# TensorE transposes of an attention stage written as fp32 products with the identity

## What was changed

Each `pe.transpose(out, data, identity)` of the attention stage becomes `pe.matmul(out, data, identity, start=True, stop=True)`, most of them through a new helper `turn`. Operands, shapes, order and semaphores stay as they were, and so does the number of instructions. Transposes in other stages are not touched.

```diff
+        def turn(pe, out, src, unit):
+
+            return pe.matmul(out, src, unit, start=True, stop=True)
+
...
-                    mm = pe.transpose(out[0:HD, c * TC:(c + 1) * TC], xhat[:, c, k * HD:(k + 1) * HD], ident[0:TC, 0:TC])
+                    mm = turn(pe, out[0:HD, c * TC:(c + 1) * TC], xhat[:, c, k * HD:(k + 1) * HD], ident[0:TC, 0:TC])
...
-                mm = pe.transpose(Tb[0:TC, e * TC:(e + 1) * TC], P[u % 3][:, e, TC:KW], ident[0:TC, 0:TC])
+                mm = pe.matmul(Tb[0:TC, e * TC:(e + 1) * TC], P[u % 3][:, e, TC:KW], ident[0:TC, 0:TC],
+                               start=True, stop=True)
             if c:
                 for e in range(2):
-                    mm = pe.transpose(Tb[0:TC, KW + e * WB:KW + (e + 1) * WB], P[u % 3][0:WB, e, 0:TC], ident[0:WB, 0:WB])
+                    mm = pe.matmul(Tb[0:TC, KW + e * WB:KW + (e + 1) * WB], P[u % 3][0:WB, e, 0:TC], ident[0:WB, 0:WB],
+                                   start=True, stop=True)
...
-                mm = pe.transpose(out[0:TC, r * 128:(r + 1) * 128], O[n][:, r * TC:(r + 1) * TC], ident[:])
+                mm = turn(pe, out[0:TC, r * 128:(r + 1) * 128], O[n][:, r * TC:(r + 1) * TC], ident[:])
...
-                    mm = pe.transpose(out[0:TC, c * D + k * HD:c * D + (k + 1) * HD], k2T[p][:, k, c * TC:(c + 1) * TC],
+                    mm = turn(pe, out[0:TC, c * D + k * HD:c * D + (k + 1) * HD], k2T[p][:, k, c * TC:(c + 1) * TC],
                                       ident[0:HD, 0:HD])
```

More of the change, by code:

```diff
@@ L761, in transpose_o @@
                 for c in range(NC):
-                    mm = pe.transpose(out[0:HD, c * TC:(c + 1) * TC],
+                    mm = turn(pe, out[0:HD, c * TC:(c + 1) * TC],
                                       src[:, c, k * NG:(k + 1) * NG, :].rearrange("p h e -> p (h e)"),
@@ L824, in transpose_so @@
                 for c in range(NC):
-                    mm = pe.transpose(out[0:HD, c * TC:(c + 1) * TC], soL[:, c, k * HD:(k + 1) * HD], ident[0:TC, 0:TC])
+                    mm = turn(pe, out[0:HD, c * TC:(c + 1) * TC], soL[:, c, k * HD:(k + 1) * HD], ident[0:TC, 0:TC])
                 mm.then_inc(B_full, 1)
@@ L878, in transpose_h @@
                 for c in range(NC):
-                    mm = pe.transpose(out[0:HD, c * TC:(c + 1) * TC], X2[:, c, k * HD:(k + 1) * HD], ident[0:TC, 0:TC])
+                    mm = turn(pe, out[0:HD, c * TC:(c + 1) * TC], X2[:, c, k * HD:(k + 1) * HD], ident[0:TC, 0:TC])
                 mm.then_inc(B_full, 1)
```

## The program it belongs to

```python
H, E, WINDOW = 12, 16, 64
xn = _ln(x, ln1_g, ln1_b)
qkv = (xn @ attn_qkv_w + attn_qkv_b).reshape(B, L, 3, H, E)
...
scores = jnp.where(mask, -10000.0, jnp.einsum('bhqe,bhke->bhqk', q, k) * scale)
ao = jnp.einsum('bhqk,bhke->bhqe', jax.nn.softmax(scores, axis=-1), v)
ao = ao @ attn_proj_w + attn_proj_b
...
q2 = jax.nn.elu(q2) + (1.0 + 0.0001)
k2 = jax.nn.elu(k2) + (1.0 + 0.0001)
num = jnp.einsum('blhe,blhef->blhf', q2 * scale, jnp.cumsum(kv, axis=1))
so = (num / den).reshape(B, L, D) @ ssm_out_w + ssm_out_b
so = _ln(so, ssm_ln_g, ssm_ln_b)
x2 = x + (ao + so) @ out_w + out_b
h = _ln(x2, lnm_g, lnm_b)
```

## The kernel as it stood

| | before |
|---|---|
| median of 3 runs | 3692.9 us |
| lowest and highest | 3670.31 and 3701.17 us |
| profiled execution, its own time | 3681.31 us |
| its span | 3679.6 us |
| mean granted TensorE clock over the span | 0.783 |
| TensorE matmul, busy | 2941.1 us, 80% |
| VectorE, busy | 1635.1 us, 44% |
| ScalarE, busy | 1170.1 us, 32% |
| GpSimd, busy | 1039.2 us, 28% |

### Its profile

One profiled execution on the slowest core, in us unless ns is written; L12 is line 12 of the kernel. 1 busy time (PEld: TensorE's weight loads), 2 busy tenths in 40 slices (PEclk: granted clock), 3 DMA queues, 4 the chain that ended last, 5 costly groups with the idle time before them and its releaser, 6 DMA issues. The chain is left out here.

```text
span 3679.6 us, 60340 instructions
## 1 busy us (share of the span) xinstructions
PE 2941.1 (80%) x16617; PEld 2153.6 (59%) x16617; DVE 1635.1 (44%) x4704; ACT 1170.1 (32%) x2964; POOL 1039.2 (28%) x1132
## 2 busy tenths in 40 slices
PE   2788888888888889799526579987999747999977
PEld 1555555555555556588513358875666545677755
DVE  3455454555455454200751124436666461344433
ACT  1334333333333334222201136661212122344421
POOL 1111111111111111000127731227665127221156
PEclk9677666666666676799556679998999857999988
DMA  4655455555555454200112223332111212111123
GB/s 103 126 103 103 94 96 97 93 101 96 97 96 97 92 100 70 48 19 15 65 46 65 64 78 113 113 102 56 39 42 33 46 52 63 45 47 48 48 56 92
DMA packets 247958, 272.05 MB, mean 74 GB/s; under 512 B 63058, under 2 KB 230205, under 8 KB 244629
## 3 DMA queue, kind: packets, MB, share of 16 engines
q1 hardware_dynamic: 220118, 221.80, 28.6%
q0 software_dynamic: 27648, 47.90, 4.6%
HBM read 161.66 MB, written 107.84 MB: 73 GB/s over the span
## 5 line engine op out<-in xcount | busy, mean ns | idle before, releaser
L340 POOL TENSOR_TENSOR a_rstd<-a_bna,a_half 108x3 f32<-108x3 f32 x64 | 54.3, 854 | 839.1 <-DVE a_bna L329 839.1
L581 DVE TENSOR_REDUCE a_nmax<-a_S 108x2 f32<-108x342 f32 (+1 forms) x288 | 132.8, 465 | 280.2 <-PE a_S L569 273.3
L589 ACT ACTIVATE a_P<-a_S,a_nmax 108x171 f32<-108x171 f32 (+1 forms) x576 | 191.4, 386 | 174.4 <-DVE a_nmax L581 171.9
L611 ACT COPY a_PT<-a_T 108x342 f32<-108x342 f32 (+1 forms) x288 | 117.5, 408 | 325.4 <-PE a_T L601 294.5
L2004 POOL DMA_INDIRECT h_rows<-e_ys,h_pst x192 | 196.6, 1024 | 57.5 <-issue 56.5
L1566 POOL DMA_INDIRECT e_xs<-e0s_xst,e0s_pst x192 | 189.4, 986 | 64.3 <-issue 64.3
L441 PE MATMUL a_A<-a_xnT,a_w_qk 96*96 96x324 f32 x512 | 193.4, 533 | 9.2 <-DVE a_kT L466 7.0
L566 PE MATMUL a_S<-a_window,a_identb 108*108 108x342 bf16 (+1 forms) x288 | 123.8, 430 | 62.8 <-issue 30.0
L492 POOL TENSOR_TENSOR a_parts<-a_residue,a_parts 96x648 bf16<-96x648 f32 x64 | 90.3, 1410 | 262.8 <-ACT a_parts L485 262.8
L1782 POOL COPY e1x_w2b<-e_w 128x576 f32 x88 | 71.8, 816 | 306.7 <-PE e1x_y L1822 291.9
L347 DVE TENSOR_REDUCE a_pooled<-a_xin 84x14 f32<-84x896 f32 x128 | 136.6, 1072 | 28.2 <-DMA a_xin<-x 28.2
(11 more groups left out here) (384 smaller groups left out, 7162.3 us busy)
## 6 DMA issues: line engine op xcount, KB each, us to landing
a_stack<-a_parts_dram SPq DMA_DIRECT2D x384, 121.5 KB, 5.0
a_xin<-x SPq DMA_DIRECT2D x32, 1176.0 KB
a_parts_dram<-a_parts SPq DMA_DIRECT2D x64, 364.5 KB, 3.8
e_xs<-a_zeros SPq DMA_DIRECT2D x16, 1062.0 KB, 10.6
e0x_xb<-e_xs SPq DMA_DIRECT2D x177, 96.0 KB, 1.9
e_ys<-e0x_yo SPq DMA_DIRECT2D x177, 96.0 KB, 1.6
e_xs<-a_zeros SPq DMA_DIRECT2D x16, 528.0 KB, 11.4
e1x_xb<-e_xs SPq DMA_DIRECT2D x88, 96.0 KB, 1.9
```

The costliest lines, as they stand in the source:

```text
L581: dve.tensor_reduce(nmax[:, u % 3, :], Sb[u % 2][0:TC, 0:2 * w].rearrange("p (e k) -> p e k", e=2), AX.X, ALU.max, negate=True).then_inc(n ...
L589: ins = act.activation(P[u % 3][:, e, KW - w:KW], Sb[u % 2][0:TC, e * w:(e + 1) * w], ACT.Exp, bias=nmax[:, u % 3, e:e + 1])
```

## Timing with the edit

The edit cost 3.3% of the run time.

The changed kernel took 3800.6 us (median of 4 runs, 3793.2 to 3828.4) against 3681.6 us: a ratio of 1.033, 95% interval 1.025 to 1.041. It is slower.

A forecast was written before the change was run, and what follows sets the result against it. It took TensorE, nearly always at work in the attention stage at a low clock, as the bound. About zero direct cost and two thirds of some 190 us gained, 125 us, made about 3570 us, range 3430 to 3720.

The forecast's parts named there:

- direct cost: Attention-stage transposes made products: no instruction removed, 0.185 us per 108 columns as transpose against 0.184 as fp32 product, so about zero.
- The prediction's reading: TensorE's dense attention stretch: transposes do not count as clock activity and hold it at 1.2 GHz; products would count, allowing 2.4.
- The named way to slower: Attention stage: about 112 short products for each of 16 elements, 0.065 us dearer each, 117 us or 3810 us; slower had 0.15.
- The expected gain: Dense attention stretch: 35 us shrinks to about 23, 12 us for each of 16 elements, some 190 us, two thirds counted, 125.

## Afterwards

### Why the prediction was wrong

The prediction said faster, 3570 us, from a direct cost of about zero and a higher clock in the 35 us of each sequence in which TensorE hardly rests. The kernel became 119 us slower.

**The main cause: a block turned by an fp32 product with the identity costs TensorE two weight loads and two matmuls, where a transpose takes one of each.** TensorE executed 18409 matmuls instead of 16617, and its busy time for one sequence grew from 77.2 to 88.0 us. It was already idle only 14.0 us of a sequence's 91.2; 4.7 us of the added 10.7 went into that idle time and 6.0 us made the sequence longer (97.2 us). Issuing each transpose twice, with no product at all, cost 2.1% by itself; bf16 products of one load and one matmul in place of the transposes cost nothing (ratio 1.001).

**The step that failed: "The change removes no instruction ... So the direct cost should be about zero."** It compared matmuls by column, 0.185 us for a transpose of 108 columns and 0.184 us for 108 columns of "eight true fp32 products of 324 columns". Those eight were four products of two matmuls each. The page of the kernel before already said so: the query and key projections have 8 x 2 products in each of 16 sequences, 256 in all, and their group is marked x512, while the softmax transposes of 108 columns, 36 in each sequence, are marked x576, once each. As products, the same 576 are marked x1152, the last row:

```profile
L441 PE MATMUL a_A<-a_xnT,a_w_qk 96*96 96x324 f32 x512 | 193.4, 533 | 9.2 <-DVE a_kT L466 7.0
L598 PE MATMUL a_T<-a_ident,a_P 108*108 108x108 f32 x576 | 141.8, 341 | 0.9 <-ACT a_PT L611 0.6
...
L602 PE MATMUL a_T<-a_ident,a_P 108*108 108x108 f32 x1152 | 210.5, 317 | 5.3 <-ACT a_PT L617 2.4
```

Counting calls against the page's count would have doubled the price. The Trainium skill, "Perfetto Trace Analysis", section "Transposes", asks for the transpose operation instead of a standard matmul. The runs agree: here it is worth 3.3%.

**A second, smaller cost was not seen at all: short products do not get cheaper with fewer columns.** At the lower clock a matmul of a 63-column product block takes 0.23 us, as long as one of 108 columns (0.22); with each transpose issued twice it was 0.15 and 0.22 us. That is 0.16 us more for each of the 24 such blocks of a sequence, at most some 60 us in all by an estimate at the lower clock, and it fits the loss that the doubling leaves over: 119 us for the products against 74 for the doubled transposes, each beside its own kernel before, with intervals that just overlap. With the streams cut to 32 columns a matmul still took 0.19 to 0.21 us, so the stream does not set it. The weight loads of a group kept their 0.84 and 0.79 us when it was cut; that they set the pace is argued from that, since no run changed them.

**The clock rose, but not for the reason given.** It went from 0.66 to 0.73 between 300 and 1400 us. The prediction's reading was that transposes do not count as activity for the clock and products do. It is refuted: doubled transposes alone brought 0.74, and products of one pass 0.65. The Trainium skill's page "TensorE: Matmul & The Clock Gate", section "Part 4: PE-mode transpose", says that transposes do not bring up the higher clock as other matmuls do; by it the added transposes should have left the mean clock near 0.66, and the measurement decides against it here, for fp32 transposes. What lifted it is open. The higher clock paid part of the cost back: with the softmax weights alone as products the clock stayed at 0.66 and the kernel lost 3.1%, about as much as with 52 more blocks a sequence turned that way at 0.73 (3.3%). The changed kernel's own sequences show it too. Two of them, with the same work, took 101.4 us at a clock of 0.66 and 85.5 us at 0.88 (window; length; busy time and instructions of PE, weight loads, DVE, ACT, POOL; clock, DMA share, GB/s):

```profile
530.10:631.50 101.40, 96.12 (x619) 74.88 (x618) 47.65 (x130) 33.96 (x85) 14.71 (x12) 0.66 0.50 91
348.80:434.30 85.50, 75.06 (x620) 57.82 (x619) 47.45 (x130) 33.79 (x85) 14.71 (x12) 0.88 0.54 101
```

At 0.66 the kernel before needed 91.2 us for a sequence on average, so by an estimate the products cost some 10 us a sequence at a like clock, of which the mean of 97.2 us still shows 6.

**The named way to slower had the sign and nearly the time by a wrong sum.** The prediction named one way to lose: short products with wide weights cost 0.25 us each, 0.065 us more than a transpose, which with no gain of clock gave 3810 us. That 0.25 us was again the price of one of two matmuls. Measured at the lower clock a block cost 0.195 us (108 columns) and 0.265 us (63 columns) more, of which the clock and the idle time gave most back, so that the nearness to 3800.6 us is luck.

**The expected gain itself was smaller than thought.** The 35 us around the start of a sequence's query projections, in which TensorE is nearly always at work at the lower clock, were to shrink to 23, 12 us for each sequence and some 190 us in all. The kernel before needed 91.2 us for a sequence on average. Its shortest, of 13 in the trace, took 85.4 us, the shortest of the changed kernel 85.5, and of the one-pass products 85.3; in none of the seven kernels was one under 84.4 us, though the clock in these short ones ranged from 0.68 to 0.88. So these runs leave about 6 us a sequence to be gained, an estimate of 93 us in all; what keeps a sequence from being shorter was not traced. Taking work from TensorE gave nothing either: the one-pass products took 45 us of it in 1100 us (ratio 1.001), while TensorE's waits for VectorE's normalised input and ScalarE's softmax grew from 23.5 to 49.1 us and the granted clock over the span fell slightly (0.770 to 0.777 in ten runs, against 0.782 to 0.791 in thirteen of before). Added TensorE work showed in the time, removed work did not.

### What to carry to other kernels

Before pricing an operation by instructions of the same shape, count how many instructions the profile shows for each call in the code: an fp32 product appears here as two loads and two matmuls, a transpose of fp32 data as one. Turn fp32 data with the transpose operation, above all in blocks of few columns. And a higher granted clock for the kernel as a whole is not yet a gain: here it rose together with work that cost more than it gave.

### What was not expected of the hardware

- The parts do not add up in the profiled executions, though the ratios' intervals would allow it, and the clock differs between them: products for the softmax weights alone cost 3.1% at 0.66, for the others alone 1.5% at 0.71, for all 3.3% at 0.73.
- Streaming 32 columns instead of 108 or 63 made the kernel slower, 3841.1 us against 3800.6 in its own comparison with before (1.048 against 1.033): each matmul became only 0.01 to 0.03 us shorter, and the granted clock fell from 0.73 to 0.68. TensorE was busy for 1001.6 of 1100 us there, the most of all kernels, so there the highest busy share went with a lower clock than the changed kernel's.
- One block of 108 columns took 0.445 us as a product at the lower clock, 0.245 at the higher, and 0.25 as a transpose at the lower. The Trainium skill, "FP8 and Floating Point Precision", section "TensorE Precision Notes", says that true fp32 takes four passes; an estimate by it, taking a column a cycle, is 4 x 108 columns at 1.2 GHz, 0.36 us. The trace agrees within a group, where matmuls start 0.18 us apart, 0.36 us for a block's two; the rest of the 0.445 us is the step to the next group.
